# A routed mixture of experts beside a decaying scan: the routing's last steps moved, and the first experts' quarter moves reordered

### What does this kernel compute?

```
xn = layernorm(x)
p = xn @ W_in.T;  state_t = d*state_(t-1) + (1-d)*p_t,  d = sigmoid(decay)
A = states @ W_out.T + bias
scores = softmax(xn @ wg_router.T)            # 32 experts
w, e = top 6 of each token, w normalised to sum 1
position of a choice = its rank among the choices of that expert
                       (choices beyond the capacity of 768 are dropped)
M = sum over a token's choices of w * ((silu(xe@w_gate[e]) * (xe@w_up[e])) @ w_down[e])
shared = (silu(xn@ws_gate) * (xn@ws_up)) @ ws_down       # hidden size 704; an expert has 352
out = x + A + M + shared
```

### What does the change do?

Six edits. (1) On VectorE the routing steps are called earlier: `main_slots` takes `expert_order`'s place behind the first scan of sequence 3, the others move up by one, `extra_range` is called behind the fourth scan and `nobody_reads` behind the first base of sequence 2. `expert_order` moves behind the low parts WIDE and NARROW of unit 0 and works in two halves of 16 experts, in another scratch buffer. (2) The low parts of unit 0's GATE and UP weights and of sequence 0's xT are made by GpSimd, ahead of its wait for the places; a new semaphore s_w0 tells TensorE of the two weights. (3) On ACT `xg_hi(0)` (the high part of xT of sequence 0) is called ahead of `st_hi(2)` instead of after w_hi UP. (4) `quarters` takes the issuing engine and the rows of the split; SP issues the first eight moves of unit 8, ACT the other eight, in unit 7 behind w_hi UP. (5) SP issues the moves of unit 10 ahead of the last four shared stores and ahead of `rank_set(2)` and `rank_set(3)`. (6) s_w is counted up by 3 at WIDE of unit 0, so that later counts stay.

```diff
+        def quarters(queue, u, which=range(QUARTERS)):
+            par, last = u % 2, blocks(u) - 1
+            for t in range(blocks(u)):
+                queue.wait_ge(s_gat[par][t], 16 * (rank_of(u) // 2 + 1))
+            for a_ in which:
+                for b in range(QUARTERS):
...
                 if t == TILES - TPB:
-                    quarters(SH)
-                    quarters(SH + 1)
+                    quarters(sp, SH, range(QUARTERS // 2))
+                    quarters(sp, SH + 1)
+                    quarters(sp, SH + 2)
                 store_shared(t)
...
             rank_set(2, SPLITS * 2)
             for r in range(3, E):
-                quarters(SH + r - 1)
+                if r > 3:
+                    quarters(sp, SH + r - 1)
                 rank_set(r, SPLITS * r)
...
             pool.wait_ge(s_pre, 64)
+            def low(dst, src, hi):
+                return g.tensor_tensor(dst, src, hi.bitcast(F32), ALU.subtract)
+            pool.wait_ge(s_xth, 1)
+            low(xT_lo[0][:], xnT[:, 0], xT_hi[0][:]).then_inc(s_xt, 1)
+            for j in (GATE, UP):
+                pool.wait_ge(s_wh, j + 1)
+                low(split_part(w_lo, 0, j), raw_part(0, j), split_part(w_hi, 0, j)).then_inc(s_w0, 1)
...
             xb_hi(3)
+            xg_hi(0)
             st_hi(2)
             q(3)
             act.wait_ge(s_in, DC * B)
             w_hi_piece(0, GATE)
             w_hi_piece(0, UP)
-            xg_hi(0)
...
                     w_hi_piece(split, UP)
+                if u == SH - 1:
+                    quarters(act, SH, range(QUARTERS // 2, QUARTERS))
                 if u > SH:
                     y_out(u - 1, 0)
...
-                    if c == 0 and (u < 2 or u >= SH):
+                    if c == 0 and u == 0:
+                        pe.wait_ge(s_w0, j + 1)
+                    elif c == 0 and (u < 2 or u >= SH):
...
-                link(v.tensor_tensor(rab, down_rows(rank), along_rows(iota_e[:]), ALU.is_equal))
-                link(v.tensor_tensor(rab, rab, down_rows(iota_e[:]), ALU.mult))
-                link(v.tensor_reduce(tmp, rab, AX, ALU.add))
+                for lo in (0, E // 2):
+                    rs = slice(lo, lo + E // 2)
+                    by_rank = rc.rearrange("p (r e) -> p r e", e=E)
+                    link(v.tensor_tensor(by_rank, rank.unsqueeze(1).to_broadcast([P, E // 2, E]),
+                                         iota_e[:, rs].unsqueeze(2).to_broadcast([P, E // 2, E]),
+                                         ALU.is_equal))
+                    link(v.tensor_tensor(by_rank, by_rank,
+                                         iota_e[:].unsqueeze(1).to_broadcast([P, E // 2, E]), ALU.mult))
+                    link(v.tensor_reduce(tmp[:, rs], by_rank, AX, ALU.add))
...
             st_lo(2)
-            scans(3, [expert_order, main_slots, extra_slots, slots])
-            base(2, [lambda: w_lo_piece(0, GATE), lambda: w_lo_piece(0, UP), lambda: xg_lo(0),
-                     extra_range])
+            scans(3, [main_slots, extra_slots, slots, extra_range])
+            base(2, [nobody_reads])
             st_lo(3)
             w_lo_piece(0, WIDE_GU)
             w_lo_piece(0, NARROW_GU)
-            nobody_reads()
+            expert_order()
             mult(0)
```

More of the change, by code:

```diff
@@ L286, in build @@
         s_w = sem("weights_split")
+        s_w0 = sem("first_weights_split_by_pool")
         s_gi = sem("extra_index_staged")
@@ L358, in act_y @@
             return (NB_BIG - 1) * rank_of(u) + t + 1
+        def quarters(queue, u, which=range(QUARTERS)):
[4 more added lines that the diff above has]
+                for b in range(QUARTERS):
+                    n = blocks(u) if b * SQ < block_rows(u, last) else last
+                    queue.dma_start(xq[par][a_ * SQ:(a_ + 1) * SQ, 0:n, b, :],
+                                    xe[b * SQ:(b + 1) * SQ, 4 * par:4 * par + n, a_ * P:(a_ + 1) * P]
+                                    ).then_inc(s_xq[par], 16)
         @block.sync
@@ L455, in _ @@
                 load_tile(t % 4, tile_rows(out, t + 4))
[L456 to L466, removed]
             for t in range(TPB, TILES):
@@ L481, in _ @@
             for r in range(3, E):
-                quarters(SH + r - 1)
+                if r > 3:
+                    quarters(sp, SH + r - 1)
                 rank_set(r, SPLITS * r)
-            quarters(UNITS - 1)
+            quarters(sp, UNITS - 1)
             more = sp.value_load(cnt_i[0:1, 0:1], min_val=0, max_val=XMAX)
@@ L1205, in w_lo_piece @@
                 dve.wait_ge(s_wh, SPLITS * n + j + 1)
+                if u == 0 and j == WIDE_GU:
+                    dve.wait_ge(s_w0, 2)
                 low(split_part(w_lo, u % 2, j), raw_part(raw_half(n), j), split_part(w_hi, u % 2, j)
-                    ).then_inc(s_w, 1)
+                    ).then_inc(s_w, 3 if u == 0 and j == WIDE_GU else 1)
             v.memset(epst[:], 1e-5).then_inc(s_eps, 1)
```

### Where does the old version spend its time?

How to read it: one execution, slowest core, us unless ns; L and a number is a source line. 1 busy time by engine, 2 the same in 40 slices (tenths; PEclk the granted TensorE clock), 3 DMA queues, 4 the chain that set the end, 5 groups by cost and what they waited for, 6 DMA issues and landing times.

```text
span 987.2 us, 14064 instructions
## 1 busy us (share of the span) xinstructions
PE 934.3 (95%) x4595; PEld 839.5 (85%) x4596; DVE 640.1 (65%) x1083; ACT 498.1 (50%) x853; POOL 524.2 (53%) x408
## 2 busy tenths in 40 slices
PE   6899989999995998999999999999999999999992
PEld 6798968888883887999999999999999999889892
DVE  6789985454432575677776777677667667667650
ACT  5542414212211444666656675667566567557551
POOL 6210027777775334656666567656646546546341
PEclk9899999999997998999999999999999999999996
DMA  9405246020223569888998999998999999999842
GB/s 337 152 12 206 85 147 201 2 87 22 65 70 113 138 192 253 212 242 232 219 226 240 262 218 224 223 258 233 231 278 233 238 255 255 236 248 251 214 53 38
DMA packets 125834, 182.59 MB, mean 185 GB/s; under 512 B 19012, under 2 KB 72900, under 8 KB 125760
## 3 DMA queue, kind: packets, MB, share of 16 engines
q1 hardware_dynamic: 98864, 126.60, 41.0%
q0 software_dynamic: 26704, 55.01, 27.9%
q10 hardware_dynamic: 192, 0.07, 0.0%
HBM read 114.21 MB, written 40.85 MB: 157 GB/s over the span
## 4 chain that ended last, share of the span: by engine, by line
PE 41%; POOL 14%; issue 12%; DMA 11%; DVE 9%; SPq 8%; ACT 2%; POOLq 0%; ACTq 0%; DVEq 0%
SPq L464 8%; PE p_gu L950 7%; PE p_gu L951 7%; PE p_gu L952 7%; POOL slot_table L570 7%; DMA xnT<-xn_rows,ids 6%; PE p_y L950 4%; PE p_y L951 4%; PE p_y L952 4%; DMA xnT<-xnT 3%; POOL xnT L590 2%; POOL out L604 2%; DVE w_lo L1201 2%; DMA slot_table<-pay,slot_i 2%; PE p_gu L1034 1%
## 5 line engine op out<-in xcount | busy, mean ns | idle before, releaser
L604 POOL DMA_INDIRECT out<-rows,ids x112 | 201.5, 1799 | 225.7 <-ACT rows L663 201.3
L950 PE MATMUL p_gu<-xT_hi,w_hi 128*128 128x512 f32 (+12 forms) x800 | 281.7, 352 | 2.7 <-issue 2.7
L952 PE MATMUL p_gu<-xT_hi,w_lo 128*128 128x512 f32 (+12 forms) x800 | 281.4, 352 | 0.0
L951 PE MATMUL p_gu<-xT_lo,w_hi 128*128 128x512 f32 (+12 forms) x800 | 281.2, 352 | 0.0
L590 POOL DMA_INDIRECT xnT<-xn_rows,ids x112 | 167.3, 1494 | 67.0 <-issue 33.3
L1201 DVE TENSOR_TENSOR w_lo<-raw,w_hi 128x1024 fp32r<-128x1024 f32 (+2 forms) x136 | 163.7, 1205 | 0.5 <-ACT w_hi L663 0.5
L950 PEld LDWEIGHTS p_gu<-xT_hi,w_hi 128*128 128x128 f32 x800 | 150.8, 189 | 14.2 <-issue 3.1
L951 PEld LDWEIGHTS p_gu<-xT_lo,w_hi 128*128 128x128 f32 x800 | 151.1, 189 | 11.1
L950 PE MATMUL p_y<-w_hi,hT_hi 128*128 128x512 f32 (+1 forms) x384 | 152.9, 398 | 7.0 <-ACT rows L663 4.7
L952 PEld LDWEIGHTS p_gu<-xT_hi,w_lo 128*128 128x128 f32 x800 | 150.7, 188 | 7.4
L951 PE MATMUL p_y<-w_lo,hT_hi 128*128 128x512 f32 (+1 forms) x384 | 151.9, 395 | 0.0
(11 more groups left out here) (185 smaller groups left out, 1212.7 us busy)
## 6 DMA issues: line engine op xcount, KB each, us to landing
raw<-L_ffn_w_gate SPq DMA_DIRECT2D x32, 704.0 KB, 5.7
raw<-L_ffn_w_up SPq DMA_DIRECT2D x32, 704.0 KB, 7.6
xnT<-xnT SPq DMA_DIRECT2D x428, 48.0 KB
raw<-L_ffn_w_down SPq DMA_DIRECT2D x32, 512.0 KB, 8.2
out<-rows SPq DMA_DIRECT2D x28, 256.0 KB, 3.5
xring<-L_attn_x SPq DMA_DIRECT2D x24, 256.0 KB, 3.3
raw<-L_ffn_w_down SPq DMA_DIRECT2D x32, 192.0 KB, 9.4
xnT<-xnT SPq DMA_DIRECT2D x84, 64.0 KB
```

What stands on the lines that cost most here:

```text
L604: pool.indirect_dma_start(out=out[:, :], in_=y_sb[t][0:n, :], in_offset=None, out_offset=bass.IndirectOffsetOnAxis(ap=ids[0:n, col:col + 1 ...
L950: t_.matmul(dst, stat[0], mov[0], start=first, stop=False)
L951: t_.matmul(dst, stat[0], mov[1], start=False, stop=False)
L952: return t_.matmul(dst, stat[1], mov[0], start=False, stop=last)
```

### What were the times without the change?

| | us |
|---|---|
| median of 3 runs | 990.85 (990.73 to 994.47) |
| profiled execution | 989.07 |
| its span, first to last instruction | 987.2 |
| PE busy | 934.3 (95%) |
| DVE busy | 640.1 (65%) |
| ACT busy | 498.1 (50%) |
| POOL busy | 524.2 (53%) |
| mean granted TensorE clock | 0.977 of full speed |

### What was predicted before the run?

TensorE was taken as busy almost everywhere, gains lying in its few waits, chiefly 12.2 us for the slot table. Table 4.1 plus moves 5.0 gave 9.1 us off the 990.85 median: 982 us, range 973 to 989.

### Did it help?

The kernel now needs 0.93% less time.

The changed kernel takes 980.02 us in the median of 20 runs (976.53 to 989.15), the kernel before 989.68 in 20 runs beside them: ratio 0.9907, 95% interval 0.9890 to 0.9925. It is 9.7 us faster, with 7.4 to 10.9 in the interval; 982.0 (a gain of 9.1) was forecast. The profiled execution of after took 984.83 us (span 983.1).

A forecast was written before the change was run, and what follows sets the result against it.

The forecast's parts named there:

- Places' last steps: VectorE ahead of the places: removed or moved operations bring the places 13.5 us earlier if the remaining ones keep their length.
- Lock: GpSimd's three low parts hold up VectorE's two-input operations ahead of the places: 8.7 us lost, from 0 to 9.3.
- First choice_slot: Right behind the places, GpSimd's first choice_slot meets VectorE's two-input st_lo(3) and expert_order: 0.7 us lost, 0 to 3.
- Gain of the table: Slot table reaching TensorE: 13.5 less 8.7 less 0.7, so 4.1 us gained, between 1 and 13.5.
- TensorE before the table: TensorE reaches the table 4 to 6 us later with the lock, hidden behind the table's wait; unit 0's 2.7 wait vanishes.
- ACT's eight moves: Unit 7, ahead of silu(22): ACT's moves run 2.5 us over its gap, 0 lost to TensorE, bound 0 to 2.
- Unit 10's moves: Issued ahead of stores and rank 2's weights, they end unit 9's wait for y: 5.0 us gained, 0 to 6.1.
- Sum: Whole kernel: 4.1 from the table plus 5.0 from the moves, 9.1 us gained; chance 0.45.
- the first (xT slips past): Rival: GpSimd makes xT's low part after xb_lo(3), beside VectorE's PSUM work; 4.3 us more gained, 977.5; chance 0.22.
- The stall of unit 9: Rival: later weights keep TensorE waiting for unit 9's y, leaving a gain of 4.1 alone, 987; chance 0.19.
- SP was not held: Slower rival: SP stuck waiting for unit 10's gathers, delaying stores and rank 2's weights; 998; chance 0.06.
- The rival without a lock: Rival: GpSimd's low parts do not hold up VectorE, gain 13.5 + 5.0 less 0.7, 973; chance 0.08.

The follow-up runs named there:

- e4: The changed kernel with the three low parts (xT, GATE, UP) back on VectorE, behind the places; ratio to the kernel before 0.9871.
- e3: The changed kernel, but GpSimd takes xT's low part only after the last low part of sequence 3's xn; ratio to the kernel before 0.9876.
- e2: The quarter moves alone put into the kernel before, routing steps and low parts unchanged; ratio to the kernel before 0.9962.
- e10: The changed kernel with xT's low part later on GpSimd, GATE's and UP's on VectorE, rank 0's weights behind round 1's landing; ratio to before 0.9851.
- e11: As e10, plus SP's four shared stores held until round 4's rows have landed; 973.44 us, ratio to the kernel before 0.9821.
- e9: As e3, but SP waits until round 4's rows have landed before its four shared stores; ratio to the kernel before 0.9852.
- e7: The changed kernel, but SP issues all sixteen moves of unit 8 and ACT none; ratio to the kernel before 0.9912.
- e5: The changed kernel run once more, unaltered, for a second profile; ratio to the kernel before 0.9893.

### Why was the prediction right, and where it was not?

By its own steps:

- **Places' last steps, 13.5.** Right: e4, which has no low part on GpSimd ahead of the places, has them 13.48 earlier.
- **Lock, 8.7.** Right to a tenth, in all three places named (xb_lo(3), extra_slots, and behind them a scan where slots was named). The Trainium skill, "SBUF — State Buffer", section "SBUF: two separate sides", says that the one of the two engines that comes second is fully blocked for a whole instruction; the rows of after agree (6.88 against 2.47), and those of e4 show GpSimd held as well (5.71 against 2.00). The Trainium skill, "GPSIMD Engine Reference", section "3.1 Elementwise — side-by-side cycle accounting", gives 4.50 us for an addition of 2048 float32 columns; e3 measures 4.61 for the subtraction.
- **First choice_slot, 0.7 lost.** Within its bounds (0 to 3): from places to first send 4.69 to 5.56 in the four profiles with after's order, 5.2 in the mean, and 5.03 before.
- **Gain of the table, 4.1.** This is the step that failed. The places come 4.83 earlier (4.8 by the sum), but the table only 1.8 earlier in after's profile, and over the four profiles with after's order 4.0 of the 4.83 are given back in the mean (rounds 180.8 against 176.8 in before and e2). The assumption behind it, that the 174 us of chain hang on the places as one piece, does not hold: a round's landing depends on what SP moves at that moment (e10 against e11) and probably on what VectorE runs (e9), and the earlier rounds end beside other work of both. In before SP had issued its four stores and four reloads by 247.8 when round 4's last sends went out at 255 (landing 1.42); in after both fall together, 252.14 to 255.9 and 253.36 to 254.35 (5.28).
- **TensorE before the table.** Right: 4.4 later at the table (312.0 against 303.8, less the 3.84 of the early clock), 4 to 6 forecast; the wait of 2.7 gone; tile 11 at 6.1 where 7.5 was worked out. The table's wait was 6.1, forecast 2 to 5: the landings are the difference.
- **ACT's eight moves, 0.** Right. They ran 2.7 over the gap (2.5 forecast), nobody waited, and e7 shows that they buy nothing.
- **Unit 10's moves, 5.0.** Mechanism right: the wait of 3.45 is gone, and so are the slow matmuls behind it (a granted clock of 0.50 from 382 to 388 in before, of 1.00 from 370 to 400 in after). The gain is larger in the profiles and smaller in e2's time. The mean tail of the two profiles without them is 670.5, of the twelve with them 664.2: 6.3, just above the upper bound of 6.1. The weights were issued at 367.2 (forecast 370.3) and y evacuated at 375.8 (377.2), so even the later evacuations were in time.
- **Sum, 9.1.** 9.7 was measured, but partly by one error against another: the profiles give 0.8 for the table and 6.3 for the moves, 7.1 in all, a little under the measured interval. By the ratios of the parts alone it is 0.8 for the routing, as in the profiles, and 3.8 for the moves (1.6 to 6.0), less than their tail shows. The 2.6 us between 7.1 and 9.7 stay open, and that the sum came within 0.6 of the result is in part luck.

Of the rivals, the first (xT slips past) did not happen and was then made to happen in e3: its 4.3 was 3.6, since one operation of load_order stood 0.84 after all. The stall of unit 9 did not come back, and SP was not held: its last move ends at 365.85, in the old clock 363.8 where 367.1 was worked out. The rival without a lock is ruled out by the 8.7 us measured; what such a kernel would take, no run shows: e4, with places as early as that, has its rounds lengthened by the lock from the other side.

### What carries over to other kernels?

Work moved to an idle engine is not free when the two share a path to memory: look up what the busy engine runs at that moment, and place the moved operation beside work of another kind (e3 won 3.6 us at the places with one wait, and kept 0.84 of the stall). When a chain contains waits for its own small transfers, moving its start moves those waits against other queues' bursts, so a gain at its head is not a gain at its end until each landing has been looked at. A transfer that only one later unit needs early can go ahead of stores and of weights with slack: that shortened the tail of the profiles by 6.3 us here (3.8, with 1.6 to 6.0 in the interval, in the time of e2) and needed no second queue.

### What did the runs show of the hardware that was not expected?

- A VectorE operation of 32 columns (0.19 us alone) took 2.35 beside one GpSimd operation of 1024 columns, and a scan of 512 columns (1.23 alone) 3.35 beside the next: 2.16 and 2.12 more, so the loss did not depend on the size of the waiting operation. One with a single tensor input stood too (1.02 against 0.18 in e3).
- A GpSimd send that takes 0.98 took 1.98 to 3.00 beside VectorE's low part of 2048 columns, where its start fell into that operation.
- The same small rows of a round landed 1.28 us after the end of their last send with SP's queue quiet and 4.36 beside its stores of 256 KB; with the queue quiet 3.26 was seen too (e9), and up to 7.80 at round 1. The Trainium skill, "DMA: Bandwidth & Descriptors", section "Queues, rings and completion order", says that each DMA engine takes turns between queues packet by packet; that fits the pair, but no run here shows what the engines did inside those microseconds.
- The granted clock fell to 0.50 between 65 and 80 us in six of 14 profiled executions, of whatever kernel, with TensorE busy before and during it. By the share of each stretch this cost about 3.4 us in five of them and 1.7 in e5, which had another low stretch earlier.
